# Row maxima over strided queries, shifts sent by DMA, and bulk transfers moved to ScalarE's queue

### Which function is being tuned?

```python
xt = x.reshape(B, C, N).transpose(0, 2, 1)              # B, C, N = 16, 512, 1024
qkv = (xt @ W_qkv + b_qkv).reshape(B, N, 8, 3 * 64)
q, k, v = jnp.split(qkv, 3, axis=-1)
attn = jax.nn.softmax(jnp.einsum('bihd,bjhd->bhij', q, k) * 64 ** -0.5, axis=-1)
res = jnp.einsum('bhij,bjhd->bihd', attn, v).reshape(B, N, 512) @ W_out + b_out + xt
x = res.transpose(0, 2, 1).reshape(B, C, H, W)
y = relu6(w_guide @ mean(x, tokens))                     # 512 -> 128
y = relu6(batchnorm(w_fuse @ y))                         # 128 -> 512
out = x + y[:, :, None, None]
```

### What does the change do?

The weights of a maximum's matmul are now every fourth query of a half, starting at query `block`, instead of 128 neighbouring ones. So partition j holds, in its four columns of `top`, the maxima of the neighbouring queries 4j to 4j+3, and a DMA writes them from the 128 partitions, 16 bytes each, straight into row 64 of `q_shift`. The transposes, the ScalarE copies and their turn in the side banks are gone; the minus sign is in `k_low`, whose row is now -1. SyncE's shift DMAs are issued one step earlier in its order (at steps 4 and 12 of a head in place of 5 and 13), but not in the seam. ScalarE issues the residual loads and the stores in place of SyncE. The six parts of the next batch's first query and key projection, in the last head, are done in steps 9 to 14 in place of 11 to 15.

```diff
-QK_AT = {i: (1, i) for i in range(QK_PARTS)}
+QK_LAST_AT = {9: (0,), 10: (1,), 11: (2,), 12: (3,), 13: (4,), 14: (5,)}
+QK_AT = {0: (0,), 1: (1,), 2: (2,), 3: (3,), 4: (4,), 5: (5,)}
...
-SHIFT1_AT, SHIFT0_AT = 5, 13
+SHIFT1_AT, SHIFT0_AT = 4, 12
...
-        if h + 1 == HEADS and u in QK_EARLY_AT:
-            yield from (("qk", 0, 0, part) for part in QK_EARLY_AT[u])
+        if h + 1 == HEADS and u in QK_LAST_AT:
+            yield from (("qk", 0, 0, part) for part in QK_LAST_AT[u])
...
-        top = sb("top", [P, 2, KT])
+        top = sb("top", [P, 2, KT], F32R)
...
             def shift_operand(b, h, half):
-                sp.wait_ge(top_row_done, n_shift(b, 2 * h + half))
+                sp.wait_ge(top_done, n_shift(b, 2 * h + half))
                 sp.dma_start(q_shift[DK:DK + 1, half, :].bitcast(F32),
-                             top_row[:, half, :].bitcast(F32)).then_inc(shift_in[half], 16)
+                             top[:, h % 2, 4 * half:4 * half + 4].bitcast(F32)).then_inc(shift_in[half], 16)
...
-                    if prev and (h, u) in STORE_AT:
-                        store(b - 1, STORE_AT[h, u])
-                    if (h, u) in ACC_AT:
-                        m = ACC_AT[h, u]
-                        if prev:
-                            sp.wait_ge(stored[m], b * 16)
...
-                        load_acc(b, m)
...
-            nc.gpsimd.memset(k_low[DK:P, :, :].bitcast(F32), 1.0).then_inc(consts_done, 1)
+            nc.gpsimd.memset(k_low[DK:P, :, :].bitcast(F32), -1.0).then_inc(consts_done, 1)
...
+            def store(b, m):
+                act.wait_ge(y_done, b * CK + m + 1)
+                act.dma_start(out_v[b][:, m, :], acc[:, m, :]).then_inc(stored[m], 16)
+
+            def load_acc(b, m, prev):
+                if prev:
+                    act.wait_ge(stored[m], b * 16)
...
+                act.dma_start(acc[:, m, :], x_v[b][:, m, :]).then_inc(acc_loaded[m], 16)
...
-            def shift(b, h, half):
-                act.wait_ge(shift_ps, n_shift(b, 2 * h + half))
-                if h:
-                    act.wait_ge(shift_in[half], n_shift_dma(b, h - 1))
-                nc.scalar.activation(top_row[:, half, :], side_bank(("shift", h, half))[0:4, 0:P], ACT.Copy,
-                                     scale=-1.0).then_inc(top_row_done, 1)
...
+                    if prev and (h, u) in STORE_AT:
+                        store(b - 1, STORE_AT[h, u])
+                    if (h, u) in ACC_AT:
+                        load_acc(b, ACC_AT[h, u], prev)
...
-                first = (4 * half + block) * P
-                mm(side_bank(("max", h, i)), q_both[:, h % 2, first:first + P], k_twice[:, h % 2, half_cols[kh]],
+                queries = q_both[:, h % 2, half_cols[half]].rearrange("p (j a) -> p a j", a=4)[:, block, :]
+                mm(side_bank(("max", h, i)), queries, k_twice[:, h % 2, half_cols[kh]],
                    start=True, stop=True).then_inc(max_ps, 1)
...
-            def shift(b, h, half):
-                free(("shift", h, half))
-                pe.wait_ge(top_done, n_shift(b, 2 * h + half))
-                nc.tensor.transpose(side_bank(("shift", h, half))[0:4, 0:P], top[:, h % 2, 4 * half:4 * half + 4],
-                                    ident[:, :]).then_inc(shift_ps, 1)
-                left(("shift", h, half), *evacuated(b, ("shift", h, half)))
```

More of the change, by code:

```diff
@@ L41 @@
 MAX_UNITS = 2 * KT
-MAX_AT = {4 + i: i for i in range(12)}
-MAX_LATE_AT = {i: 12 + i for i in range(4)}
-SHIFT1_AT, SHIFT0_AT = 5, 13
+MAX_AT = {4 + i: (i,) for i in range(12)}
+MAX_LATE_AT = {i: (12 + i,) for i in range(4)}
+SHIFT1_AT, SHIFT0_AT = 4, 12
 COPY1_AT, COPY0_AT = 1, 9
[L49 to L57, removed]
+OUT_SLOTS = {(0, 0): ((3, 7), (3, 8), (3, 9), (3, 10)), (0, 1): ((4, 7), (4, 8), (4, 9), (4, 10)),
+             (1, 0): ((5, 7), (5, 8), (5, 9), (5, 10)), (1, 1): ((6, 7), (6, 8), (6, 9), (6, 10)),
+             (2, 0): ((7, 0), (7, 1), (7, 2), (7, 5)), (2, 1): ((7, 6), (7, 8), (7, 9), (7, 10))}
+TAIL_SLOTS = {(3, 0): ((0, 7), (0, 8), (0, 9), (0, 10)), (3, 1): ((1, 7), (1, 8), (1, 9), (1, 10))}
+OUT_AT, TAIL_OUT_AT = ({at: (*of, m) for of in slots for m, at in enumerate(slots[of])}
+                       for slots in (OUT_SLOTS, TAIL_SLOTS))
+SUM_SPLIT = (9, 18)
+DEN = (12, 22)
+RCP = (15, 25)
+BOTTOM = (15, 19)
+JOIN = (16, 20)
+NORM = (19, 29)
+RES = (23, 32)
 X_LOAD_AT = {6: (7, 8, 13), 7: (0, 7)}
@@ L92, in beside @@
     if u in MAX_LATE_AT:
-        items.append(("max", h, MAX_LATE_AT[u]))
+        items += [("max", h, i) for i in MAX_LATE_AT[u]]
     if u in MAX_AT and h + 1 < HEADS:
[L95 to L99, removed]
+        items += [("max", h + 1, i) for i in MAX_AT[u]]
     if u in QK_AT and h + 1 < HEADS:
-        items.append(("qk", h + 1, *QK_AT[u]))
+        items += [("qk", h + 1, 1, part) for part in QK_AT[u]]
     if u in QK_EARLY_AT and h + 2 < HEADS:
@@ L135, in side_order @@
             for item in SEAM:
-                if item[0] in ("max", "shift"):
-                    yield (item[0], 0, *(item[1:] or (0,)))
+                if item[0] == "max":
+                    yield ("max", 0, item[1])
                 if item[0] == "den":
@@ L288, in attention_block_kernel @@
         max_ps = sem("max_ps")
-        shift_ps = sem("shift_ps")
         score_ps = sem("score_ps")
@@ L298, in attention_block_kernel @@
         v_hi_done = sem("v_hi_done")
-        top_row_done = sem("top_row_done")
         p_hi_done = sem("p_hi_done")
@@ L369, in attention_block_kernel @@
         fuse_t = gate_w[:, 1, :]
-        top_row = q_shift[P - 32:P - 28, :, 0:P]
         def x_raw(j):
@@ L386, in evacuated @@
                 return max_done, n_max(b, item[1] * MAX_UNITS + item[2])
-            if item[0] == "shift":
-                return top_row_done, n_shift(b, 2 * item[1] + item[2])
             if item[0] == "den":
@@ L405, in _ @@
         def _(sp):
-            def load_acc(b, m):
-                sp.dma_start(acc[:, m, :], x_v[b][:, m, :]).then_inc(acc_loaded[m], 16)
             def load_vectors():
@@ L502, in load_gate_w @@
                 sp.dma_start(gate_w[:, :, :], gate_dram).then_inc(gate_in, 16)
-            def store(b, m):
-                sp.wait_ge(y_done, b * CK + m + 1)
-                sp.dma_start(out_v[b][:, m, :], acc[:, m, :]).then_inc(stored[m], 16)
             def attention(b, first, end, prev):
@@ L514, in attention @@
                         copy_q(b, h + 1, 0)
+                    if u == SHIFT1_AT:
+                        shift_operand(b, h, 1)
+                    if u == SHIFT0_AT and h + 1 < HEADS:
+                        shift_operand(b, h + 1, 0)
                     for item in beside(h, u):
-                        if item[0] == "shift":
-                            shift_operand(b, item[1], item[2])
                         if whole(item):
@@ L528, in attention @@
                         keep_gate_w()
-                    if prev and (h, u) in STORE_AT:
-                        store(b - 1, STORE_AT[h, u])
-                    if (h, u) in ACC_AT:
-                        m = ACC_AT[h, u]
-                        if prev:
-                            sp.wait_ge(stored[m], b * 16)
-                        elif m == 0:
-                            sp.wait_ge(w_lo_done, CK + 1)
-                            sp.wait_ge(b_ps, 1)
-                        load_acc(b, m)
             def seam(b):
@@ L572, in _ @@
             spread_rcp(BATCH - 1, HEADS - 1, 1)
[L573 to L576, removed]
         @block.gpsimd
@@ L701, in add_gate @@
                                      bias=y2[:, 3, m:m + 1]).then_inc(y_done, 1)
+            def store(b, m):
[4 more added lines that the diff above has]
+                    act.wait_ge(stored[m], b * 16)
+                elif m == 0:
+                    act.wait_ge(w_lo_done, CK + 1)
+                    act.wait_ge(b_ps, 1)
+                act.dma_start(acc[:, m, :], x_v[b][:, m, :]).then_inc(acc_loaded[m], 16)
             def qk(b, h, half):
@@ L784, in attention @@
                             qk(b, item[1], item[2])
-                        if item[0] == "shift":
-                            shift(b, item[1], item[2])
                         if item[0] == "den":
@@ L810, in seam @@
                         v(nb, item[1])
-                    if item[0] == "shift":
-                        shift(nb, 0, 0)
                     if item[0] == "qk early":
@@ L854, in _ @@
                 add_gate(BATCH - 1, m)
+                store(BATCH - 1, m)
+            for m in range(CK):
+                act.wait_ge(stored[m], BATCH * 16)
         @block.vector
@@ L1238, in shared @@
                     qk(b, *item[1:], prev)
-                if kind == "shift":
-                    shift(b, item[1], item[2])
                 if kind == "den":
@@ L1284, in attention @@
                             shared(item, b)
-                    if has_next and h + 1 == HEADS and u in QK_EARLY_AT:
```

(5 more changed lines are left out.)

### Where does the old version spend its time?

The page is one execution under the profiler, slowest core; times in us unless marked ns, Lnnn a source line. Parts: engine busy times, 40 slices in busy tenths (PEclk is TensorE's granted clock), DMA queues, the critical chain, the costliest instruction groups (busy, mean ns, idle before and its releaser), DMA issues.

```text
span 4458.8 us, 79782 instructions
## 1 busy us (share of the span) xinstructions
PE 4147.0 (93%) x17448; PEld 3206.9 (72%) x17448; DVE 3527.1 (79%) x6097; ACT 3166.5 (71%) x5893; POOL 3169.0 (71%) x2504
## 2 busy tenths in 40 slices
PE   7999999999999999999999999999999999999997
PEld 5777777777777777777777777777777777777775
DVE  6878878788787887878878788787887878788786
ACT  5767767678676786767767677676776767777676
POOL 3867867678676785767867678676786767767676
PEclk9999999999999999999999999999999999999998
DMA  3323223232232322323223232232322323232231
GB/s 102 71 61 93 58 55 95 63 87 59 60 89 66 86 57 66 83 66 89 61 65 79 62 93 63 66 79 57 95 60 71 81 57 88 64 77 73 60 86 50
DMA packets 243790, 322.81 MB, mean 72 GB/s; under 512 B 107952, under 2 KB 109488, under 8 KB 243248
## 3 DMA queue, kind: packets, MB, share of 16 engines
q1 hardware_dynamic: 225968, 285.37, 25.4%
q10 hardware_dynamic: 17280, 31.46, 2.2%
HBM read 113.26 MB, written 34.60 MB: 33 GB/s over the span
## 4 chain that ended last, share of the span: by engine, by line
PE 61%; DMA 12%; DVE 10%; issue 8%; ACT 6%; SPq 1%; POOL 1%; DVEq 1%; ACTq 0%; POOLq 0%
PE ps_p L1130 11%; PE ps_p L1162 8%; PE ps_s L1192 8%; PE ps_s L1193 7%; PE ps_o L1211 7%; PE ps_o L1206 7%; PE ps_p L1113 6%; DMA k_twice<-q_both 4%; PE ps_s L1149 4%; DMA q_shift<-q_shift 3%; DVE top_half L934 3%; ACT p_raw L781 3%; DVE ps_t L989 2%; DVE acc L952 2%; DMA rcp_dram<-rcp_sp 1%
## 5 line engine op out<-in xcount | busy, mean ns | idle before, releaser
L607 POOL TENSOR_TENSOR p_lo<-p_raw,p_hi 128x512 fp32r<-128x512 f32 x1792 | 2289.7, 1291 | 822.4 <-ACT p_raw L781 779.9
L934 DVE TENSOR_REDUCE top_half<-ps_p 128x1 f32<-128x512 f32 x2048 | 1407.2, 687 | 482.4 <-PE ps_p L1162 468.3
L767 ACT ACTIVATE p_hi<-ps_s 128x512 fp32r<-128x512 f32 x2048 | 1223.8, 598 | 664.5 <-PE ps_s L1193 633.9
L989 DVE TENSOR_TENSOR ps_t<-ps_t,p_raw 128x512 f32<-128x512 f32 x1536 | 1062.3, 692 | 83.7 <-ACT p_raw L781 75.0
L781 ACT ACTIVATE p_raw<-ps_s 128x512 f32<-128x512 f32 x1792 | 1067.2, 596 | 2.3 <-POOL p_lo L607 1.1
L1192 PE MATMUL ps_s<-q_both,k_twice 128*128 128x512 f32 x2048 | 825.6, 403 | 121.1 <-DMA q_shift<-q_shift 92.1
L1162 PE MATMUL ps_p<-k_twice,q_both 128*128 128x512 f32 x2048 | 843.3, 412 | 97.9 <-DMA q_both<-qk_low 30.5
L1211 PE MATMUL ps_o<-p_lo,vv 128*128 128x512 f32 x2048 | 819.7, 400 | 28.3 <-POOL p_lo L607 27.8
L1206 PE MATMUL ps_o<-p_hi,vv 128*128 128x512 f32 x2048 | 818.8, 400 | 0.0
L1193 PE MATMUL ps_s<-q_shift,k_low 65*128 65x512 f32 x2048 | 817.5, 399 | 0.0
L1162 PEld LDWEIGHTS ps_p<-k_twice,q_both 128*128 128x128 f32 x2048 | 389.3, 190 | 313.1 <-DVE acc L952 98.6
(11 more groups left out here) (105 smaller groups left out, 5433.1 us busy)
## 6 DMA issues: line engine op xcount, KB each, us to landing
k_twice<-q_both SPq DMA_DIRECT2D x512, 128.0 KB, 2.3
acc<-in_x_dram SPq DMA_DIRECT2D x66, 512.0 KB, 6.2
k_low<-qk_low SPq DMA_DIRECT2D x256, 128.0 KB, 2.3
q_both<-qk_low SPq DMA_DIRECT2D x256, 128.0 KB, 2.2
q_shift<-q_both SPq DMA_DIRECT2D x256, 128.0 KB
side<-rcp_dram SPq DMA_DIRECT2D x256, 128.0 KB, 3.3
out_dram<-acc SPq DMA_DIRECT2D x64, 512.0 KB, 2.9
gate_w<-in_x_dram ACTq DMA_DIRECT2D x75, 256.0 KB, 2.8
```

The source lines that it names most:

```text
L607: nc.gpsimd.tensor_tensor(out=p_lo[:, g % LO_BUFS, :], in0=p_raw[:, g % RAW_BUFS, :], in1=p_hi[:, g % HI_BUFS, :].bitcast(F32), op=ALU.sub ...
L767: nc.scalar.activation(p_hi[:, g % HI_BUFS, :], ps_s[:, g % SCORE_BANKS, :], ACT.Exp, scale=SCALE).then_inc(p_hi_done, 1)
L934: nc.vector.tensor_reduce(out=top_half[:, 4 * half + block, kh:kh + 1], in_=side_bank(("max", h, i)), op=ALU.max, axis=AX_X).then_inc(max_ ...
L989: nc.vector.tensor_tensor(out=p_sum[:, :] if kt == KT - 1 else ps_t[:, :], in0=ps_t[:, :], in1=p_raw[:, g % RAW_BUFS, :], op=ALU.add).then ...
```

### What were the times without the change?

| | before |
|---|---|
| time, median of 3 runs | 4485.78 us (4483.15 to 4486.73) |
| profiled execution: its time, its span | 4460.62 us, 4458.8 us |
| granted TensorE clock, mean | 0.985 of full speed |
| TensorE matmul busy | 4147.0 us, 93% |
| TensorE weight load busy | 3206.9 us, 72% |
| VectorE, ScalarE, GpSimd busy | 79%, 71%, 71% |
| chain that ended last, by engine | PE 61%, DMA 12%, DVE 10%, issue 8%, ACT 6% |
| transposes of `top` | 256, 271 ns each as recorded |
| ScalarE copies of the transposed row | 256, 266 ns each |
| residual loads `acc<-in_x_dram`, SyncE's queue | 512 KB each, 6.2 us to landing |
| stores `out_dram<-acc`, SyncE's queue | 64 of 512 KB, 2.9 us to landing |

### Faster or slower?

Change in run time: +0.48%.

The changed kernel takes 4501.07 us (median of 8 runs, 4497.83 to 4518.13) where before takes 4482.19 us: 1.0048 of before, with a 95% interval of 1.0033 to 1.0063. By that ratio, which is estimated from the single runs, it is slower by about 21 us (the medians alone lie 18.9 us apart); 94 us less were forecast. The profiled execution has a span of 4496.5 us and a mean granted clock of 0.980; it lies 37.7 us above the profiled execution of before, more than the medians do, and sums taken from the two traces are to be read against that. One run further down, of the kernel with neighbouring queries and bulk transfers on SyncE, took 5040.94 us at a granted clock of 0.748; it counts in that kernel's median of 4428.30 us, but not in its ratio.

The account below looks back on a forecast made before the run. TensorE, busy 4147 of 4458.8 us (93%), was taken as the bound; 28 + 51 + 25 - 10 = 94 us would come off 4485.8, giving about 4392 us. Predicted 4390 us, range 4330 to 4440 us.

Parts of the forecast that it names:

- three gains in its sum: Savings of 28 us from removed transposes, 51 us of waits for shifts, and 25 us of waits for q_both.
- taking the strided load as hidden: Maxima's weights at every fourth query: a load needs about 0.13 of a matmul's 0.23 us, so no cost.
- strongest risk: Strided load at three times its length, 0.39 us: 2048 maxima lose 328 us, about 4720 us; chance of slower 0.12.
- The transposes, forecast at 28 us: On TensorE behind the maxima: 256 transposes of about 0.11 us each go, saving 28 us.
- The queue, forecast at 51 us: Residual loads on ScalarE's queue end each batch's 3.40 us wait for a row of shifts: 15 x 3.4 us.
- The 10 us set aside for ScalarE's issuing: ScalarE issues 128 transfers, about 0.4 us each, 51 us; perhaps 10 us delay exponentials that TensorE waits for.
- The earlier projection, forecast at 25 us: Next batch's first projection ends one step earlier, so 15 waits for q_both, 30.5 us, nearly go: 25 us.

### Why was the prediction wrong?

**The main cause.** The kernel became slower by 0.48% because TensorE's weights for the row maxima are read at every fourth query. With neighbouring queries put back and nothing else changed, the kernel took 0.9965 of before in place of 1.0048, 37 us less; with strided weights put into the old kernel alone it took 1.0153, 69 us more. The recorded load went from 190 to 309 ns. Without this cost the change would have gained 0.35%, still far from the 2.1% forecast: two of the three gains in its sum did not come either.

**The step that failed: taking the strided load as hidden.** The prediction reckoned that a weight load needs 0.13 of the 0.23 us that a matmul gives it, and put a load at every fourth query at nothing. The 0.13 us came from matmuls whose weights lie side by side. A strided load is hidden when it starts on time, and not when it is held up. In the changed kernel, a maximum whose load starts on time, and then one whose load starts late, since VectorE has yet to empty a bank (start, length, engine; PEld is the load, PE the matmul):

```profile
1738.17 0.31 PEld L1150 LDWEIGHTS ps_p<-k_twice,q_both 128*128 128x128 f32 x1
...
1738.40 0.39 PE L1150 MATMUL ps_p<-k_twice,q_both 128*128 128x512 f32 x1
...
1738.63 0.39 PE L1101 MATMUL ps_p<-res_hi,wout_hi 128*128 128x512 f32 x1
...
1894.38 0.31 PEld L1150 LDWEIGHTS ps_p<-k_twice,q_both 128*128 128x128 f32 x1 [0.20 <-DVE acc L940]
1894.45 0.55 PE L1150 MATMUL ps_p<-k_twice,q_both 128*128 128x512 f32 x1
...
1894.84 0.39 PE L1101 MATMUL ps_p<-res_hi,wout_hi 128*128 128x512 f32 x1
```

In the kernel before, a late one:

```profile
1879.67 0.19 PEld L1162 LDWEIGHTS ps_p<-k_twice,q_both 128*128 128x128 f32 x1 [0.21 <-DVE acc L952]
1879.74 0.44 PE L1162 MATMUL ps_p<-k_twice,q_both 128*128 128x512 f32 x1
...
1880.01 0.40 PE L1113 MATMUL ps_p<-res_hi,wout_hi 128*128 128x512 f32 x1
```

On time, the next matmul follows 0.23 us behind the maximum, as it does behind other matmuls: the longer load is hidden. Late, it follows after 0.39 us in place of 0.27. The start times of all maxima at the full clock in the traces give this (a load is counted as late when it begins over 0.06 us behind the start of the matmul ahead; a step is the time from a maximum's matmul to the next matmul):

| | late loads | mean step behind them | median step behind the others |
|---|---|---|---|
| kernel before | 569 | 0.296 us | 0.231 us |
| kernel before, strided weights alone | 547 | 0.399 us | 0.232 us |
| changed kernel, neighbouring queries put back | 455 | 0.293 us | 0.231 us |
| changed kernel | 459 | 0.396 us | 0.231 us |

So a late load costs 0.103 us more when it is strided: 459 of them 47 us in the changed kernel, 547 of them 56 us in the old one. Summed over all 2048 maxima (a step counted as 1 us at most), the steps grow by 41 us and by 59 us, where 37 and 69 us were measured. Of the 459 late loads, 284 waited until VectorE had emptied an output projection's bank; behind these the mean step is 0.402 us, and 0.283 us with neighbouring queries. The prediction named a visible load as its strongest risk, but at three times its length and for every maximum; at 1.6 times it shows for the late ones, about a quarter. It had the evidence at hand: the weight loads of the maxima sat idle for 313 us before the change, 98.6 of them until VectorE had emptied a bank. Why the old kernel loses 69 us and the new one 37 is explained in part by its larger number of late loads; the clock may do the rest (in the profiled executions its mean went from 0.985 to 0.983 with strided weights in the old kernel and from 0.976 to 0.980 in the new one), which is argued and not shown.

**The transposes, forecast at 28 us, were sized rightly.** With contiguous weights, old queues and old place of the projection the kernel took 0.9927 of before, 33 us less (25 to 40 by its interval). This is a net figure, with the shift transfers of 128 pieces in it.

**The queue, forecast at 51 us, failed: the wait was moved and not ended.** Four residual loads of 512 KB held up a small transfer whatever queue they were on. On one queue it was a row of shifts (3.40 us of idle TensorE in one batch, 50 us in the fourth heads of all 16, so the size of the term was right), on two it was the copy of the low queries (4.33 us in one batch, 74 us in all), which comes after a copy of keys that took 6.95 us in place of 2.3. With the loads cut to an eighth of their bytes the wait for that copy fell from 106.6 to 35.4 us and the time by 77 us. With strided weights the new queue was worth 20 us by the ratios, with contiguous weights nothing that was measured; each of the two is a comparison of kernels measured beside different kernels before, and why they differ was not settled. The 10 us set aside for ScalarE's issuing were not measured by themselves.

**The earlier projection, forecast at 25 us, failed too.** It was to end 30.5 us of waits for a copy at the seam; 32 us of them are left in the changed kernel. The copy that TensorE waits for there does not hang on the projection's last matmul but on the order of the engines that pass its result on. In the kernel before, ScalarE's copy began 0.94 us after that matmul and the transfer 1.70 us after it, from start to start:

```profile
1671.70 0.39 PE L1130 MATMUL ps_p<-x_hi,wqkv_lo 128*128 128x512 f32 x1
...
1672.64 0.69 ACT L707 ACTIVATE q_both<-ps_p,b_qk 128x512 fp32r<-128x512 f32 x1
1672.79 0.46 SPq L493 DMA_DIRECT2D side<-rcp_dram  x1
1673.40 1.13 SPq L448 DMA_DIRECT2D k_twice<-q_both  x2
```

In the changed kernel:

```profile
1681.82 0.39 PE L1118 MATMUL ps_p<-x_hi,wqkv_lo 128*128 128x512 f32 x1
...
1684.44 0.69 ACT L699 ACTIVATE q_both<-ps_p,b_qk 128x512 fp32r<-128x512 f32 x1
1685.26 0.47 SPq L489 DMA_DIRECT2D side<-rcp_dram  x1
...
1685.87 1.14 SPq L443 DMA_DIRECT2D k_twice<-q_both  x2
```

Now the result lies ready, and the copy still comes in its old place, 2.62 us after the matmul; the transfer goes out behind the one of the reciprocals, 4.05 us after it. TensorE has less left to do meanwhile, so it waits longer: 29.2 us a run with the earlier projection and 21.2 without, in kernels that differ in nothing else. Their times differ by 0.0018, within the intervals.

**A price that no term had: the clock behind a long wait.** In the changed kernel, after 4.33 us without a matmul, the granted clock was 0.61 of full speed over 4 us; the ten steps from 1821.30 to 1825.41 took 4.11 us where ten at 0.23 take 2.30, 1.8 us more. The kernel before paid nearly as much behind its wait of 3.40 us, where ten steps from 1815.65 to 1819.61 took 3.96 us and the clock was 0.57:

```profile
1816.00:1820.00 4.00, 4.00 (x12) 3.17 (x11) 1.89 (x3) 1.28 (x3) 0.00 (x0) 0.57 0.25 56
```

So this is no new cost of the change, except for its growth. Over the whole traces the clock stood at its lower level for 139 us before and 185 us after; the steps of TensorE in these stretches took 47 and 62 us longer than at 0.231 us each (steps over 0.48 us left out). By this estimate the clock adds about 15 us; no run took it alone away.

**The sum, by ratios of the runs:** missing transposes -0.0073, earlier projection +0.0018, bulk transfers on ScalarE's queue +0.0020, strided weights +0.0083; together +0.0048, about 21 us. Each is the step from one kernel to the next on the way from before to the changed one, so they add up by construction, and on another way they come out otherwise (strided weights +0.0153 in the old kernel, ScalarE's queue -0.0044 with strided weights). The second and the third are within the overlap of their intervals; the first and the last are not.

### What carries over to other kernels?

An overlapped cost that grows is free only where the engine runs ahead; count how often its start is held up by a semaphore before calling it hidden, since each of those times pays most of the difference (0.10 of 0.12 us here). A bulk transfer on another queue takes a small transfer out of its order, but not its bytes off the DMA engines: look for the next small transfer that is due during it. And before bringing a producer forward, find what its consumer really waits for; here it was the order of the engines in between.

### What did the runs show of the hardware?

- Weights of 4 bytes an element read with a stride of 16 bytes: a load of 128x128 took a mean of 309 ns in the changed kernel and 310 ns in the old one, where neighbouring elements took 192 and 190 ns. The Trainium skill, page "SBUF — State Buffer", section "Door 1: The DMA port swizzle", says that accesses within one 16-byte line run at full bandwidth, that each new line costs, and that for fp32 one can stride by 4 for free. The traces fit a price for new lines, though no other stride was run, and disagree with a free stride of 4 for weights: at just that stride the load took 1.6 times as long.
- Two queues do not shield a small copy: 6.95 us for a copy between partitions that takes 2.3 us, at a DMA share of 0.94 and 279 GB/s. The Trainium skill, page "DMA: Bandwidth & Descriptors", section "Issuing engines are not separate DMA queues", says that transfers issued by different engines end on the same 16 DMA engines and interleave there; the trace agrees: with the loads on ScalarE's queue cut to an eighth of their bytes, 71 us of the waits for SyncE's copy were gone.
- A transfer of 128 pieces of 16 bytes from 128 partitions into one row took 2.0 us to land (median). In the chain of waits at a seam it took 2.04 us (start 1720.25), and the transfer of four rows that it replaces 1.80 us (start 1707.65 in the kernel before).
- TensorE's granted clock fell from its full level (2.4 GHz) to half of it (1.2 GHz) for some microseconds behind a wait of 4.33 us in the changed kernel, and behind one of 3.40 us in the kernel before, with matmuls 0.43 us apart in place of 0.23.
